# Two transformer layers on eight cores: row maxima subtracted by TensorE in layer 1's cross attention, first loads split over two queues, and a new order of steps

## The chip, the cores and the metric

The kernel runs on all 8 cores of one Trainium2 chip. Two cores share one of the 4 batch elements; each computes layer 0 for all 256 tokens of it and layer 1 for its own 128 query rows. The metric is the device time in microseconds of the slowest core.

## What is computed

Two layers follow each other. Each has self attention, cross attention to a context of 64 keys, and an MLP, each behind a LayerNorm and with a residual. The width is 128 and there are 16 heads, of 8 dimensions in layer 0 and 64 in layer 1. Cut to what matters:

```python
def layer0(x, context):                      # HD = 8, scale 8 ** -0.5
    h = layernorm(x, ln1); x = x + mha(h, h)        # ph "sa0"
    h = layernorm(x, ln2); x = x + mha(h, context)  # ph "ca0"
    h = layernorm(x, ln3)
    return x + gelu(h @ w1.T + b1) @ w2.T + b2      # ph "ff0"

def layer1(x, context):                      # D_HEAD = 64, scale 64 ** -0.5
    x = attn(ln(x, 1), ln(x, 1)) + x                # ph "sa1"
    x = attn(ln(x, 2), context) + x                 # ph "ca1"
    a, gate = split(ln(x, 3) @ Wp + bp)             # ph "ff1"
    return a * gelu(gate) @ Wf + bf + x
```

All attention is softmax over the keys of `q @ k.T * scale`, with the values applied to the probabilities.

## The kernel before

One string, `ORDER`, lists steps in the order in which every engine goes through them. A step is a token such as `T` or `s1` under a phase (`sa0:`, `ca0:`, `ff0:`, `sa1:`, `ca1:`, `ff1:`; `pre:` for work that depends on weights and context alone, and for `hot`). The n-th appearance of a token in a phase is its step n, so T(1) is the second transpose. TensorE (PE), VectorE (DVE) and ScalarE (ACT) each walk through the whole list and take the part of each step that is theirs. So the list sets each engine's row of instructions, and an instruction that waits holds back all that stand behind it on its engine. GpSimd (POOL) has an order of its own, written out phase by phase.

PE writes to a ring of PSUM banks (8 at first, 7 from the step w2 of ff0 on), in the order of the list; a step waits until the engine that reads the bank's former content has taken it (`bank_full`, `bank_taken`).

The steps of which the prediction speaks:

- Start. SP issues x, wq0, wv0, twice ct, kv0, rows, wb, kv1, wc and wd on its queue (L305 to L315); ACT issues vec and wk0 on its own (L668, L669). PE first runs 9 matmuls of zeros (`WARM`, L344). `ln` (DVE L841, L843, L845), POOL's `rstd` (L955) and `nm` (DVE L848, output z) are a LayerNorm; `T` transposes z (PE L352) and DVE scales it to h (L888). `hot` is two filler matmuls of zeros whose result nobody reads (L546). ACT copies wq0 and wk0 to `dense` (L679). `bd` (L363) makes biases. `q0`, `k0` (L358) and `v0` (L369, needs wv0) are the projections.
- Layer 0's self attention. `b0` (L381) makes scores with queries on the rows, of which DVE takes the maxima (L867). `c0` (L393) makes them again with keys on the rows; `e0` (L403) subtracts the maxima on PE, by a matmul with the identity, and ACT takes the exponentials (L698). `pv0` (L416), `o0`, `oT` and `wo0` finish it. `ck0` (L454, L455) projects the context and needs ct and kv0.
- Layer 0's cross attention. `q0c` (L494), `n0` (PE L501 and DVE's maxima, L893), `s0` (L509), `x0` (L515, evicted by ACT as `augc`, L725), `a0` (L524, then ACT's exponentials, L734), `pvc0` (L428). Both `n0` are followed by two maxima of DVE each. a0(0) needs s0 and x0(0), a0(1) needs x0(1).
- Work that depends on weights or context: `cv1` (L470, ACT evicts it, L774 and L775), `qk` (L574, needs wc), `g1` (L488), `vw` (L480). It can stand wherever a bank is free. POOL splits wv1, part of wc, into `wvh` and `wvl` (L1005, L1007); this stands in POOL's row ahead of the first `rstd` of ca0.
- The MLP of layer 0: `w1` (L551), `w2` (L562). Layer 1's self attention: `split`, `t1` (L583), `v1` and `r1` (both L333), `n1` (DVE's reciprocals; POOL divides, L1015, for six of eight pairs), `x1` (L608), `pv1` (L620), `wo1` (L643).
- Layer 1's cross attention. `s1` (L533) makes one PSUM bank of scores for 4 heads, [128 queries, 4 x 64 keys]. For row block 0 (`ACT_ROWS`) DVE takes the negated maxima (L899) and ACT does the exponential with the maximum as its bias, one head at a time, with the sum beside it (L718). For row blocks 1 to 3 DVE takes the maxima (L901), subtracts them from the scores into SBUF (`less`, which is the space of kp; L903) and so frees the bank, and ACT does one exponential over all 4 heads (L722). `nr` is DVE's sum (L912) and reciprocal (L914). POOL multiplies for blocks 0 to 2 (L1021) and DVE for block 3 (L917). `pT` (L540) transposes the probabilities, and `pvc1` (L631) applies vw.
- ff1: `wp` (L653) and `w2` (L562), then the output is stored.

## Time and profile before

| what | us |
|---|---|
| median of 2 runs | 100.04 (100.0 and 100.09) |
| the profiled execution, its own time | 99.78 |
| its span on the slowest core, core 5 | 98.0 |
| spans of the 8 cores | 96.4 to 98.0 |
| busy on core 5: PE, DVE, ACT, POOL | 86.0, 54.1, 52.2, 32.1 |

The profile is of one execution, and the span goes from the first to the last instruction of a core. "idle before" in a row, in brackets, is the time that the engine waited ahead of that instruction and what released it. Matmuls overlap, and their ends are modelled. A matmul in full fp32 is listed as two instructions. Line numbers are those of the kernel before.

### The profile page before, as it was taken

Reading aid. Unit: us, or ns where it says so; the run is one execution under the profiler, and the core shown is the slowest. Engines: PE = TensorE matmul, PEld = TensorE weight load, DVE = VectorE, ACT = ScalarE, POOL = GpSimd, SP = SyncE. Lnnn points to the kernel's source line nnn. Section 1 sums busy time; section 2 is a strip of 40 time slices with the busy share of each in tenths; the row PEclk is TensorE's granted clock in tenths of the full one; section 3 lists DMA queues with packets and bytes.
Section 4 is the critical chain, followed back from the end, with each engine's and each line's share of the span. In section 5 each row is a group of like instructions: output and inputs, shape, how many; then the busy total and the mean of one; then the engine's idle time right before and its main releaser. Section 6 shows DMA issues by size and latency. Waiting matters only on the chain.

```text
span 98.0 us, 2069 instructions; the slowest of 8 cores (96.4 to 98.0 us)
## 1 busy us (share of the span) xinstructions
PE 86.0 (88%) x757; PEld 70.0 (71%) x757; DVE 54.1 (55%) x151; ACT 52.2 (53%) x139; POOL 32.1 (33%) x54
## 2 busy tenths in 40 slices
...
DMA packets 2056, 7.24 MB, mean 74 GB/s; under 512 B 416, under 2 KB 1152, under 8 KB 1664
## 3 DMA queue, kind: packets, MB, share of 16 engines
...
q8 instruction: 6, 0.10, 0.4%
...
## 4 chain that ended last, share of the span: by engine, by line
PE 66%; DVE 10%; DMA 8%; ACT 6%; POOL 4%; issue 3%; SPq 0%; ACTq 0%
PE bank L333 9%; DMA wa<-wa_in 8%; PE bank L393 4%; PE bank L416 4%; PE bank L620 4%; PE bank L403 4%; PE bank L583 4%; PE bank L608 4%; POOL rstd L955 3%; PE bank L562 3%; PE bank L381 3%; PE bank L653 2%; PE bank L643 2%; PE bank L631 2%; PE bank L551 2%
## 5 line engine op out<-in xcount | busy, mean ns | idle before, releaser
L955 POOL TENSOR_TENSOR rstd<-ve,minus_half 128x1 f32<-128x1 f32 x10 | 5.5, 550 | 34.5 <-DVE ve L845 34.3
L867 DVE TENSOR_REDUCE mx<-bank 128x2 fp32r<-128x512 f32 x16 | 9.9, 685 | 2.3 <-PE bank L381 2.0
L698 ACT ACTIVATE probs<-bank 128x512 f32<-128x512 f32 x16 | 8.3, 604 | 4.7 <-PE bank L403 4.6
L841 DVE BATCH_NORM_STATS2 stats<-bank 128x6 f32<-128x128 f32 x8 | 2.4, 296 | 11.9 <-PE bank L562 4.6
L704 ACT ACTIVATE pn<-bank,less 128x256 f32<-128x256 f32 x16 | 7.4, 479 | 2.7 <-DVE less L920 2.7
L1015 POOL TENSOR_TENSOR pn<-pn,rden 128x512 f32<-128x512 f32 x6 | 6.1, 1040 | 7.0 <-DVE rden L924 7.0
L546 PE MATMUL bank<-blank 128*128 128x256 f32 x36 | 6.7, 309 | 0.0
L832 DVE RECIPROCAL rden<-bank 128x8 f32<-128x8 f32 (+1 forms) x6 | 1.3, 223 | 9.5 <-PE bank L436 9.3
L963 POOL TENSOR_TENSOR xb<-x,rows 128x128 f32<-128x128 f32 x9 | 4.0, 460 | 7.2 <-DVE x L881 7.1
...
L546 PEld LDWEIGHTS bank<-blank 128*128 128x128 f32 x36 | 5.4, 202 | 0.5 <-issue 0.2
L920 DVE TENSOR_REDUCE less<-bank 128x2 f32<-128x512 f32 x8 | 5.5, 688 | 0.4 <-PE bank L333 0.2
L933 DVE COPY probs<-bank 128x512 f32<-128x512 f32 x8 | 5.4, 681 | 0.4 <-PE bank L608 0.4
L344 PE MATMUL bank<-blank 128*128 128x512 f32 x9 | 4.2, 646 | 1.5 <-DVE blank L837 1.5
L352 PE MATMUL bank<-vec,z 128*128 128x128 f32 x10 | 3.2, 319 | 2.0 <-DVE z L848 1.8
L393 PE MATMUL bank<-qf,kp 32*128 32x256 f32 x64 | 4.6, 400 | 0.4 <-issue 0.4
L333 PE MATMUL bank<-hh,th 128*128 128x256 f32 x16 | 4.8, 302 | 0.0
L403 PE MATMUL bank<-identr,mx 128*128 128x256 f32 x32 | 4.8, 292 | 0.0
L403 PEld LDWEIGHTS bank<-identr,mx 128*128 128x128 f32 x32 | 4.0, 188 | 1.1 <-issue 1.0
L608 PE MATMUL bank<-vec,pn 128*128 128x128 f32 x32 | 4.7, 276 | 0.0
L888 DVE TENSOR_SCALAR h<-bank,vec 128x128 f32<-128x128 f32 x10 | 4.1, 406 | 0.9 <-PE bank L352 0.8
L333 PE MATMUL bank<-hh,tl 128*128 128x256 f32 x16 | 4.5, 283 | 0.0
...
## 6 DMA issues: line engine op xcount, KB each, us to landing
...
x<-x_in SPq DMA_DIRECT2D x1, 128.0 KB, 3.4
```

Source lines behind the costliest of these rows:

```text
L333: ins = pe.matmul(dst, a[p], b[q], start=start and n == 0, stop=stop and n == 2)
L393: pe.matmul(ps[:, k * TOK:(k + 1) * TOK], kp[r, i, tile(k)], qf[r, :], start=k == 0, stop=False, tile_position=(R * g, 0), skip_group_chec ...
L403: ins = pe.matmul(bank[b][:].rearrange("p (k q) -> p k q", k=QT)[:, :, tile(q)], mx0[:, q, i, g:g + 1].broadcast_to([P, P]), identr[:].uns ...
L546: pe.matmul(ps[:, 0:TOK], blank[:, 0:P], blank[:, 0:TOK], start=True, stop=True)
L608: ins = pe.transpose(ps[:, tile(QT * g + t)], pn[:, i % NP, g, tile(t)], ident)
L698: act.activation(probs[:, slot_of[(*step, g)], :], ps[:], ACT.Exp, scale=SCALE0).then_inc(done, 1)
L704: ins = act.activation(pn[:, i % NP, g, :], ps[:, g * TOK:(g + 1) * TOK], ACT.Exp, bias=less1[:, n:n + 1], accum_out=rsum1[:, n:n + 1])
L867: dve.tensor_reduce(mx0[:, :, n, 2 * half + g], ps[:].rearrange("p (q k) -> p q k", q=QT), AX_X, ALU.max, negate=True).then_inc(done, 1)
L920: dve.tensor_reduce(less1[:, 2 * i:2 * i + 2], ps[:].rearrange("p (g k) -> p g k", g=2), AX_X, ALU.max, negate=True).then_inc(less1_set, 1)
L933: dve.tensor_copy(probs[:, slot_of[(*step, 0)], :], ps[:]).then_inc(done, 1)
L955: pool.tensor_tensor(rstd[:, i:i + 1], ve[:, i:i + 1], minus_half[:], ALU.pow).then_inc(rstd_set, 1)
L1015: pool.tensor_tensor(p, p, spread(rden1[:, 2 * i:2 * i + 2], TOK), ALU.mult).then_inc(pool_normed, 1)
```

## The change

Three things change, and the diff has all of them but the new `ORDER`, of which two lines stand here.

1. Layer 1's cross attention. For row blocks 1 to 3 (`ADDED_ROWS`) DVE takes the negated maxima only, as fp32r (`mxr`), and the scores stay in their bank. A new step `a1` has PE add the negated maxima to the bank by a matmul with the identity, and ACT reads the bank for its exponential. DVE's three subtractions are gone.
2. Loads. SP issues x in two halves, each with a semaphore of its own, and then waits until the first weights have landed before it issues wv0 and all the others. ACT issues vec and then wq0 and wk0 as one load of 512 KB.
3. The steps stand in a new order.

```diff
-ACT_ROWS = (0,)
+ACT_ROWS, ADDED_ROWS = (0,), (1, 2, 3)
 ORDER = """
...
-up T s1 s1 s1 nr s1 pre: vw ca1: pT pT pvc1 nr pT pT pvc1 pvc1 pvc1 nr pre: hot hot ca1: nr ff1: ln pre: hot ff1: nm T
...
+wo1 ca1: up sa1: wo1 pre: vw ca1: T s1 s1 s1 s1 a1 a1 a1 nr nr pT pT nr nr ff1: ln ca1: pvc1 pT pT pvc1 pvc1 pvc1 pre:
...
-        mxq = sb("mxq", [P, 4, 4])
-        less = kp
+        mxq, mxr = sb("mxq", [P, 4, 4]), sb("mxr", [P, 4, 4], F32R)
...
         @block.sync
         def _(sp):
-            sp.dma_start(x[:], x_in.rearrange("(t p) d -> p t d", p=P)).then_inc(x_loaded, 16)
-            sp.dma_start(w("wq0", 0, 4 * P), wa_in[:, WA_AT["wq0"]:WA_AT["wq0"] + 4 * P]).then_inc(wq0_loaded, 16)
+            for t in range(QT):
+                sp.dma_start(x[:, t, :], x_in[tile(t), :]).then_inc(x_loaded[t], 16)
+            sp.wait_ge(wqk0_loaded, 16)
             sp.dma_start(w("wv0", 0, D), wa_in[:, WA_AT["wv0"]:WA_AT["wv0"] + D]).then_inc(wv0_loaded, 16)
             for twice in range(2):
                 sp.dma_start(ct[:, twice, :], ctx_in).then_inc(ctx_loaded, 16)
...
-                    pe.matmul(ps[:, 0:TOK], h[:, 0:P], g1[:, i * TOK:(i + 1) * TOK], start=True, stop=True).then_inc(full, 1)
+                    pe.matmul(ps[:, 0:TOK], h[:, 0:P], g1[:, i * TOK:(i + 1) * TOK], start=True, stop=i in ACT_ROWS, skip_group_check=True).then_inc(full, 1)
+                elif kind == "a1":
+
+                    row = ADDED_ROWS[i]
+                    pe.wait_ge(mxq_set, s1_nth["s1", ph, row] + 1)
+                    b, _ = banks.use[("s1", ph, row), 0]
+                    pe.matmul(bank[b][:, 0:TOK], identr[:], mxr[:, row, :].unsqueeze(2).broadcast_to([P, 4, KEYS]), start=False, stop=True,
+                              skip_group_check=True).then_inc(less_max, 1)
...
             act.dma_start(vec[:], vec_in).then_inc(vec_loaded, 16)
-            act.dma_start(w("wk0", 0, 4 * P), wa_in[:, WA_AT["wk0"]:WA_AT["wk0"] + 4 * P]).then_inc(wk0_loaded, 16)
+            act.dma_start(wa[:, 0:WA_AT["wv0"]], wa_in[:, 0:WA_AT["wv0"]]).then_inc(wqk0_loaded, 16)
...
-            for a, (name, loaded) in enumerate((("wq0", wq0_loaded), ("wk0", wk0_loaded))):
-                act.wait_ge(loaded, 16)
+            act.wait_ge(wqk0_loaded, 16)
+            for a, name in enumerate(("wq0", "wk0")):
...
-                    act.wait_ge(*taken(step))
-                    act.activation(pq[:, n, :], less[:, n, :], ACT.Exp).then_inc(pq_set, 1)
...
+                elif kind == "a1":
+                    row = ADDED_ROWS[i]
+                    act.wait_ge(less_max, i + 1)
+                    b, _ = banks.use[("s1", ph, row), 0]
+                    act.activation(pq[:, s1_nth["s1", ph, row], :], bank[b][:, 0:TOK], ACT.Exp).then_inc(bank_taken[b], 1)
...
                 if ph == "sa0":
-                    dve.wait_ge(x_loaded, 16)
+                    dve.wait_ge(x_loaded[t], 16)
...
-                    dve.tensor_reduce(mxq[:, n, :], src, AX_X, ALU.max).then_inc(mxq_set, 1)
-                    dve.wait_ge(mxq_set, n + 1)
-                    dve.tensor_tensor(less[:, n, :].rearrange("p (h k) -> p h k", h=4), src, spread(mxq[:, n, :], KEYS), ALU.subtract).then_inc(done, 1)
+                    dst = mxq[:, n, :] if i in ACT_ROWS else mxr[:, i, :]
+                    dve.tensor_reduce(dst, src, AX_X, ALU.max, negate=True).then_inc(mxq_set, 1)
```

At the start, the new order drops the filler ahead of T(0) and has one more behind T(1).

PE's row in layer 0's cross attention, from q0c (L494) to pvc0 (L428), before the change:

```order
L494 MATMUL bank<-h,wb 128x128 x2
L501 MATMUL bank<-kxh,qch 128x512 x4
L509 MATMUL bank<-qc,kx 128x256 x8
L515 MATMUL bank<-identr,mxc 128x128
L546 MATMUL bank<-blank 128x256 x2
L524 MATMUL bank<-augc,maskx 128x128 x8
L515 MATMUL bank<-identr,mxc 128x128
L546 MATMUL bank<-blank 128x256 x4
L524 MATMUL bank<-augc,maskx 128x128 x8
L428 MATMUL bank<-probs,vb 32x128 x8
```

The same place after it, where L502 is n0, L471 cv1, L516 x0, L510 s0, L525 a0 and L554 the filler:

```order
L502 MATMUL bank<-kxh,qch 128x512 x2
L471 MATMUL bank<-ct,kv 128x64 x8
L502 MATMUL bank<-kxh,qch 128x512 x2
L516 MATMUL bank<-identr,mxc 128x128
L510 MATMUL bank<-qc,kx 128x256 x8
L525 MATMUL bank<-augc,maskx 128x128 x8
L554 MATMUL bank<-blank 128x256 x2
L516 MATMUL bank<-identr,mxc 128x128
L554 MATMUL bank<-blank 128x256 x4
L525 MATMUL bank<-augc,maskx 128x128 x8
L554 MATMUL bank<-blank 128x256 x6
L429 MATMUL bank<-probs,vb 32x128 x16
```

cv1 has moved in between the two n0, x0(0) ahead of s0, and both pvc0 behind the last fillers.

PE's row from the gap ahead of the MLP to t1, before the change (L470 cv1, L352 T, L574 qk, L551 w1, L339 and L562 w2, L583 t1):

```order
L470 MATMUL bank<-ct,kv 128x64 x8
L352 MATMUL bank<-vec,z 128x128 x2
L574 MATMUL bank<-wc 128x128 x8
L551 MATMUL bank<-h,wb 128x256 x4
L339 MATMUL bank<-xb,vec 128x128 x2
L562 MATMUL bank<-wb,gT 128x128 x8
L574 MATMUL bank<-wc 128x128 x8
L546 MATMUL bank<-blank 128x256 x2
L352 MATMUL bank<-vec,z 128x128 x2
L583 MATMUL bank<-h,wqk 128x128 x8
```

And after it (L489 is g1, L353 T, L559 w1, L340 and L570 w2, L582 qk, L591 t1):

```order
L489 MATMUL bank<-kb,kv 128x128 x8
L353 MATMUL bank<-vec,z 128x128 x2
L559 MATMUL bank<-h,wb 128x256 x4
L340 MATMUL bank<-xb,vec 128x128 x2
L570 MATMUL bank<-wb,gT 128x128 x8
L582 MATMUL bank<-wc 128x128 x16
L353 MATMUL bank<-vec,z 128x128 x2
L591 MATMUL bank<-h,wqk 128x128 x12
```

g1 stands where cv1 was, and qk(0) has moved from ahead of w1 to behind w2. vw (L480, now L481) has moved to where g1 was, between the last wo1 and T of ca1.

DVE's row in layer 1's cross attention before the change (L899, L901 maxima, L903 subtraction, L912 sum, L914 reciprocal):

```order
L899 TENSOR_REDUCE mxq<-bank 128x4
L901 TENSOR_REDUCE mxq<-bank 128x4
L903 TENSOR_TENSOR kp<-bank,mxq 128x256
L901 TENSOR_REDUCE mxq<-bank 128x4
L903 TENSOR_TENSOR kp<-bank,mxq 128x256
L914 RECIPROCAL rrow<-rsum 128x4
L901 TENSOR_REDUCE mxq<-bank 128x4
L903 TENSOR_TENSOR kp<-bank,mxq 128x256
L912 TENSOR_REDUCE rsum<-v 128x4
```

And after it:

```order
L907 TENSOR_REDUCE mxq<-bank 128x4
L907 TENSOR_REDUCE mxr<-bank 128x4 x3
L916 RECIPROCAL rrow<-rsum 128x4
L914 TENSOR_REDUCE rsum<-v 128x4
L916 RECIPROCAL rrow<-rsum 128x4
```

The three subtractions are gone, and all four maxima stand ahead of the first reciprocal.

## Rows read from the trace of the kernel before

**Rows 1.** The page's engines: busy us (share of the span) and instructions.
```profile
PE 86.0 (88%) x757; PEld 70.0 (71%) x757; DVE 54.1 (55%) x151; ACT 52.2 (53%) x139; POOL 32.1 (33%) x54
```

**Rows 2.** Span of two cores, and core 0 in time order: start, us, engine, line.
```profile
core 0: 97.2 us, clock 1.000
...
core 5: 98.0 us, clock 1.000
...
8.34 1.10 PE L358 MATMUL bank<-h,dense 128*128 128x256 f32 x4 [0.55 <-ACT dense L679]
```

**Rows 3.** Core 5 in time order, the start.
```profile
8.62 0.51 ACT L679 ACTIVATE dense<-wa 128x128 f32<-128x128 f32 x2 [4.14 <-DMA wa<-wa_in]
...
9.07 1.10 PE L358 MATMUL bank<-h,dense 128*128 128x256 f32 x4 [1.50 <-ACT dense L679]
...
10.01 0.61 PE L369 MATMUL bank<-wa,h 128*128 128x128 f32 x4
...
10.88 0.74 PE L381 MATMUL bank<-kph,qh 32*128 32x256 f32 x8 [0.26 <-ACT kph L693]
```

**Rows 4.** Windows of core 5; last columns: granted clock, DMA share, GB/s.
```profile
4.00:4.75 0.75, 0.75 (x3) 0.56 (x3) 0.52 (x3) 0.48 (x2) 0.00 (x0) 1.00 0.09 3
4.75:5.75 1.00, 1.00 (x5) 0.80 (x3) 0.80 (x5) 0.00 (x0) 0.74 (x2) 1.00 0.66 217
5.75:6.75 1.00, 1.00 (x9) 0.80 (x8) 0.81 (x3) 0.00 (x0) 0.35 (x1) 1.00 0.99 305
```

**Rows 5.** Core 5 in time order, PE in layer 0's cross attention.
```profile
35.24 1.25 PE L501 MATMUL bank<-kxh,qch 128*128 128x512 f32 x4
36.42 1.15 PE L509 MATMUL bank<-qc,kx 32*128 32x256 f32 x16
...
38.29 0.44 PE L524 MATMUL bank<-augc,maskx 32*128 32x128 f32 x8
```

**Rows 6.** Core 5 in time order, PE round the MLP of layer 0.
```profile
45.43 1.90 PE L470 MATMUL bank<-ct,kv 96*128 96x64 f32 x16
47.16 0.75 PE L352 MATMUL bank<-vec,z 128*128 128x128 f32 x2
47.84 1.16 PE L574 MATMUL bank<-wc 64*128 64x128 f32 x16
...
51.21 1.95 PE L562 MATMUL bank<-wb,gT 128*128 128x128 f32 x16
...
55.96 2.05 PE L583 MATMUL bank<-h,wqk 128*128 128x128 f32 x16
```

**Rows 7.** Core 5 in time order, layer 1's cross attention on DVE, POOL and PE.
```profile
84.42 0.42 DVE L903 TENSOR_TENSOR kp<-bank,mxq 128x256 f32<-128x256 f32 x1
84.77 0.41 DVE L912 TENSOR_REDUCE rsum<-v 128x4 f32<-128x256 f32 x1
...
85.46 1.18 POOL L1021 TENSOR_TENSOR v<-v,rrow 128x256 f32<-128x256 f32 x2 [0.69 <-DVE rrow L914]
...
87.58 1.58 PE L631 MATMUL bank<-vw,probs 128*128 128x128 f32 x12
```

**Rows 8.** Core 6 in time order, the start.
```profile
6.02 0.55 ACT L679 ACTIVATE dense<-wa 128x128 f32<-128x128 f32 x2 [2.12 <-DMA wa<-wa_in]
6.05 0.27 PE L352 MATMUL bank<-vec,z 128*128 128x128 f32 x1
...
6.83 1.13 PE L358 MATMUL bank<-h,dense 128*128 128x256 f32 x4
```

**Rows 9.** DMA issues of core 5: KB, us from issue to landing.
```profile
x<-x_in SPq DMA_DIRECT2D x1, 128.0 KB, 3.4
...
out<-x SPq DMA_DIRECT2D x1, 64.0 KB, 1.6
```

**Rows 10.** Core 5 in time order, POOL from the landing of wc.
```profile
23.90 1.04 POOL L1005 CAST wvh<-wc 128x1024 fp32r<-128x1024 f32 x1 [1.63 <-DMA wc<-wc_in]
...
32.14 1.16 POOL L955 TENSOR_TENSOR rstd<-ve,minus_half 128x1 f32<-128x1 f32 x2 [4.72 <-DVE ve L845]
```

More of the change, by code:

```diff
@@ L87 @@
 ORDER = """
-pre: hot sa0: ln ln nm nm T pre: hot hot sa0: T pre: hot hot sa0: bd q0 k0 v0 v0 b0 b0 c0 b0 e0 b0 b0 pre: ck0 sa0: c0
-e0 b0 pv0 b0 b0 pv0 c0 e0 c0 e0 o0 o0 pv0 pv0 o0 o0 ca0: ln ln sa0: oT oT wo0 ca0: nm sa0: wo0 pre: ck1 ca0: nm T pre:
-hot ca0: T up q0c up q0c n0 n0 s0 x0 pre: hot ca0: a0 x0 pre: hot hot ca0: a0 pvc0 pre: hot hot hot ca0: pvc0 o0 o0
-ff0: ln ln nm ca0: oT ff0: nm ca0: oT ff0: up ca0: wo0 wo0 pre: cv1 ff0: T up T sa1: ln pre: qk ff0: w1 w1 sa1: ln
-ff0: w1 sa1: nm ff0: w1 w2 pre: qk hot sa1: nm T split T split up up t1 t1 v1 r1 r1 r1 r1 n1 n1 n1 t1 n1 t1 v1 x1 v1
-v1 r1 x1 r1 n1 x1 r1 n1 x1 r1 n1 pv1 x1 pv1 n1 x1 x1 wo1 x1 pv1 pv1 wo1 ca1: ln sa1: wo1 ca1: nm sa1: wo1 pre: g1 ca1:
-up T s1 s1 s1 nr s1 pre: vw ca1: pT pT pvc1 nr pT pT pvc1 pvc1 pvc1 nr pre: hot hot ca1: nr ff1: ln pre: hot ff1: nm T
-pre: hot ff1: up pre: hot ff1: wp wp wp wp w2
+sa0: ln ln nm nm T pre: hot hot sa0: T pre: hot hot hot sa0: bd q0 k0 v0 v0 b0 b0 c0 e0 b0 pre: ck0 sa0: b0 c0 b0 e0
+b0 pv0 b0 c0 b0 e0 pv0 c0 e0 o0 o0 pv0 pv0 o0 o0 ca0: ln ln nm sa0: oT pre: hot sa0: oT wo0 ca0: nm sa0: wo0 pre: ck1
+ca0: T pre: hot ca0: T up up pre: hot ca0: q0c q0c n0 pre: cv1 ca0: n0 x0 s0 a0 pre: hot ca0: x0 pre: hot hot ca0: a0
+pre: hot hot hot ca0: pvc0 pvc0 o0 o0 ff0: ln ca0: oT ff0: ln ca0: oT ff0: nm ca0: wo0 wo0 ff0: nm pre: g1 ff0: T T w1
+w1 up up sa1: ln ff0: w1 sa1: ln nm nm ff0: w1 w2 pre: qk qk sa1: T T split t1 t1 t1 split up v1 t1 v1 r1 r1 n1 r1 v1
+up n1 r1 n1 v1 x1 n1 r1 x1 r1 x1 r1 n1 x1 r1 n1 pv1 pv1 n1 x1 wo1 n1 x1 wo1 x1 x1 ca1: ln sa1: pv1 ca1: nm sa1: pv1
+wo1 ca1: up sa1: wo1 pre: vw ca1: T s1 s1 s1 s1 a1 a1 a1 nr nr pT pT nr nr ff1: ln ca1: pvc1 pT pT pvc1 pvc1 pvc1 pre:
+hot hot ff1: nm pre: hot hot ff1: T up pre: hot ff1: wp wp wp wp w2
 """
@@ L235, in build @@
         sums = bank[RING]
-        x_loaded, vec_loaded, rows_loaded = sem("x_loaded"), sem("vec_loaded"), sem("rows_loaded")
-        wq0_loaded, wk0_loaded, wv0_loaded = sem("wq0_loaded"), sem("wk0_loaded"), sem("wv0_loaded")
+        x_loaded = [sem(f"x_loaded{t}") for t in range(QT)]
+        vec_loaded, rows_loaded = sem("vec_loaded"), sem("rows_loaded")
+        wqk0_loaded, wv0_loaded = sem("wqk0_loaded"), sem("wv0_loaded")
         wb_loaded, wc_loaded, wd_loaded = sem("wb_loaded"), sem("wc_loaded"), sem("wd_loaded")
```

29 lines of the change are left out of this document (11 added, 18 removed).

## The prediction

> **What bounds the kernel.** I read the page's table of engines first [rows 1]: TensorE is busy for 88% of the span, so time can only go where PE waits, or where work stands in its row ahead of what others wait for. Next the spans of the cores, beside the start of the first projection, q0 (L358) [rows 2, 3]. Core 0 starts q0 at 8.34 and ends at 97.2; core 5, the slowest, starts at 9.07 and ends at 98.0. From q0 to the end both take 88.9 us, at a granted clock of 1.000. So the slowest core is slowest because of its start, and a microsecond won or lost anywhere after it counts in full.
>
> Then the start on core 5 in time order [rows 3]. What holds it is one load: ACT's copy `dense` waits 4.14 us for `wa` and runs at 8.62, q0 follows at 9.07, the values v0 at 10.01 and the first scores b0 at 10.88. The windows [rows 4] show how that load comes: almost nothing moves from 4.0 to 4.75 us, then 217 and 305 GB/s.
>
> Last I read three later stretches in time order: layer 0's cross attention [rows 5], the gaps round the MLP of layer 0, where PE waits for a LayerNorm [rows 6], and layer 1's cross attention [rows 7].
>
> **The start: −1.1.** Removed: wq0 and wk0 as two loads, with wv0, ct, kv0, rows and all the rest issued right behind them. Added: x in two halves, one 512 KB load for both weights, and a wait on SP for that load, with nine issues (wv0, twice ct, kv0, rows, wb, kv1, wc, wd) queued behind it.
> When does the 512 KB load land (call it L)? I estimate that some 90 KB of weights went before the gap. At 217 GB/s for 1 us and then 305, the other 430 KB are through 1.7 us after 4.75, at 6.45, and 6.7 with the completion. The ends are 6.0, when core 6 had both halves [rows 8], and 8.6, core 5's own landing. I take 6.7: only the small transfers fall away, and for the gap I see no cause that the change removes.
> By the weights q0 could start at L + 0.45 = 7.15 (8.62 to 9.07 is that step). The other road to q0 is T(1) and what follows it. Core 6 has T(1) at 6.05 and q0 at 6.83, 0.78 later [rows 8]. One more pair of filler matmuls there makes that about 1.0, and I assume a T(1) half a microsecond later where x comes late. So q0 at 7.5, against 9.07.
> But b0 stands behind v0 in PE's row, and v0 needs wv0, which SP now issues only at L + 0.05 = 6.75. Its 64 KB take between 1.6 us (the output store, also 64 KB, alone) and 3.4 us (x, 128 KB, beside vec) [rows 9]. I take 2.4, in between, since four small loads follow it: it lands at 9.15, v0 takes 0.6, and b0 starts at 9.8 instead of 10.88. Without that wait b0 would follow q0 by 1.81, at 9.3. So −1.1, with −1.8 (L at 6.2 and wv0 in 1.6) and 0 (L at 7.8) as the ends.
> The Trainium skill, "DMA: Bandwidth & Descriptors", section "Anatomy of one DMA — SWDGE (gpsimd) path", fits a load as a fixed 2.0 us plus its bytes over 436 GB/s. That would be 2.15 us for wv0, b0 at 9.55 and a total 0.25 lower than mine. The fit is for the other issuing path, and the store's 1.6 us in this trace lies below it, so the rows are used.
> What is queued behind wv0 starts about 2.5 us later than now. ck0 needs kv0 at about 13.5; issued near 8.2 it is covered even at x's 3.4 us. wb, kv1 and wd are needed much later. The narrow one is wc, rival 4.
>
> **Layer 0's self attention: +0.1.** The same matmuls in another order, and PE is the bound. Moving e0(0) ahead of b0(2) gives ACT its exponentials about 0.4 earlier and leaves DVE without a maximum for some 0.9 us, which it can afford. Ends −0.3 and +0.4.
>
> **Layer 0's cross attention: +1.35.** cv1 (L470, 1.8 us) comes from the gap ahead of the MLP to a place between n0(0) and n0(1). Take n0(0) at N = 35.24. Today both n0 are out at N + 1.2, s0 (1.15) fills the wait for DVE, and a0(0) is at N + 3.05 [rows 5]. After the change PE alone needs 0.6 + 1.8 + 0.6 + 0.3 + 1.1 before a0(0) (n0, cv1, n0, x0, s0): N + 4.4. DVE's second pair of maxima then ends about there too, so cv1 hides behind nothing. From a0(0) on the chain is as now, and ACT is its bound. The ends are +0.5, if PE overlaps the passes more than the row shows, and +1.8.
>
> **The gaps round the MLP: −0.55 and +0.2.** g1 (1.8 us) takes cv1's place ahead of T(0): no change. qk(0) (L574, 1.1 us) leaves its place between T(1) and w1. It ends near 48.9 and w1 follows. T(1) ends at 47.91 [rows 6], h(1) takes 0.4, and DVE no longer copies x between the two h, so w1 can start at 48.4: −0.55. Both qk now stand in the gap after w2, 2.2 us. w2 ends at 53.16 and t1 begins 2.8 later today; with T(0) held back by qk until 2.2 and h(0) behind it about 3.0: +0.2. vw moves into the gap where g1 was, of equal length: 0.
> From t1 to the last wo1 PE works back to back and keeps all its matmuls. Four t1 and four v1 now stand before x1(0), and POOL's first normalised pair has by my count 0.4 us to spare; I put 0 here, and +0.5 as the end.
>
> **Layer 1's cross attention: −1.0.** Today [rows 7] DVE makes four maxima and three subtractions of 0.42 each, and the first sum starts at 84.77. Without the subtractions the last maximum ends at 83.6. PE adds three matmuls of about 0.35, each ready before ACT, which works on row 0 until 83.6. ACT's three further exponentials follow one another until 85.0, and the evictions of vw are out of its way. Row 1's sum comes at 84.15 and its product on POOL is done at 85.4, not 86.1; POOL's last product ends at 86.0, DVE's own at 86.35. pT(2) starts at 86.1 and the last pvc1 ends near 88.15; today it ends at 89.16. Ends −0.5 (PE's new matmul is late each time) and −1.2. In ff1 one filler pair fewer stands ahead of wp, which waits for h anyway: 0.
>
> **Sum.** −1.1 + 0.1 + 1.35 − 0.55 + 0.2 − 1.0 = −1.0. The profiled execution took 99.78 us (span 98.0, 1.78 around it), 0.26 under the median of 100.04. 99.78 − 1.0 = 98.8 us, 1.2% under the median.
>
> **Rivals.**
> (1) The held-back loads eat the gain at the start: L near 7.6, or wv0 in 3.4. For it: early transfers are slow, and uneven between cores [rows 3, 8]. Against it: the 512 KB have the engines to themselves. b0 starts near 10.9 as now, and the sum is +0.1: 99.9 us.
> (2) cv1 costs little because PE would have idled: the term falls from 1.35 to 0.3. For it: DVE's four maxima take some 2.5 us in which x0(1) waits. Against it: s0 fills that wait today. 97.7 us.
> (3) Levelled cores: L about 6.2 everywhere and wv0 in 1.6 put b0 at 9.1 on the slowest: −1.8 in place of −1.1, 98.1 us.
> (4) The other side, slower. POOL's row has wvh and wvl, 3.5 us from the landing of wc, ahead of the first rstd of ca0. Today wc lands at 23.9, POOL is free at 27.4 and then waits 4.72 us [rows 10]. The need comes 1.0 us earlier after the change, so the price begins when wc is over 3.7 us later, and the whole is slower than before from about 4.7. I expect 2 to 2.5. If wc comes 7.5 us later, PE stalls for 3.8: 102.6 us. Against it: no bytes are added, and the loads behind have long rows at a high rate.
> (5) The change does not do what it says: ACT, not DVE, holds layer 1's rows, and the subtraction on PE wins only 0.4: 99.4 us.
>
> **Chances.** Forecast 0.46, (1) 0.17, (2) 0.10, (3) 0.14, (4) 0.04, (5) 0.09. The range runs from 97.4 (a little under 2) to 100.2 (a little over 1). Two per cent, about what a measurement of this kernel can tell from no change, reaches down to 98.04. Under it lie (2), half of (3) and the forecast's tail: 0.25. Over 102.04 lies (4): 0.04. Within: 0.71.
>
> **What would show it.** Right: q0 at 7.3 to 7.7 on the slowest core, v0 waiting for wv0, and b0 near 9.8; PE on cv1 while DVE waits, and a0(0) over 4 us after n0(0); w1 within 1.0 us of T(1); from T of ca1 to the last pvc1 1.0 us less than now; POOL still waiting for DVE ahead of ca0's rstd. Wrong: a wait of PE for ct or kv0 at ck0, of POOL for wc that delays rstd, or for pn at the first x1; a0(0) still 3.1 after n0(0); spans of the cores as far apart as today.

## The result, and the profile after the change

The changed kernel takes 101.18 us in the median of 40 runs, the kernel before 100.04 in 39. The ratio is 1.0069, 95% interval 1.0044 to 1.0094; a ratio compares only the fast executions (within 1.5% of the kernel's fastest, and neither half of the chip over 1% longer than the other at a lower granted clock), a median takes all. So the change made the kernel slower by 0.7%, within the 2% that count as the same, where 1.2% faster was forecast. And 101.18 us lies above the stated range of 97.4 to 100.2. Its profiled execution took 100.63 us, with a span of 98.8.

The page of the changed kernel: engines, the second line of its chain that ended last, and two DMA issues (KB, us from issue to landing).

```profile
PE 86.5 (88%) x762; PEld 71.6 (72%) x762; DVE 54.0 (55%) x148; ACT 52.5 (53%) x139; POOL 32.1 (32%) x54
...
DMA wc<-wc_in 19%; DMA wa<-wa_in 6%; ACT pn L712 5%; POOL rstd L957 4%; PE bank L591 4%; DVE less L922 3%; PE bank L570 3%; PE bank L651 2%; POOL wvl L1009 2%; PE bank L334 2%; DVE z L856 2%; PE bank L661 2%; PE bank L559 2%; PE bank L471 2%; PE bank L628 2%
...
wc<-wc_in SPq DMA_DIRECT2D x1, 1536.0 KB, 18.5
...
x<-x_in SPq DMA_DIRECT2D x2, 64.0 KB, 3.6
```

The engines' shares are those of before [rows 1] and tell nothing. The chain does: 19% of it is the landing of wc. The spans of the cores have moved apart:

```profile
core 1: 96.1 us, clock 1.000
...
core 5: 98.2 us, clock 1.000
...
core 7: 98.8 us, clock 0.981
```

They were 96.4 to 98.0 [rows 2], they are 96.1 to 98.8. To find what differs, I cut each core's timeline at marks that both kernels have: the first b0, the first LayerNorm instruction (LN) of each phase, its first T, n0, a0, t1, s1. Where the table has one number, the cores agree to 0.1 us, but for core 6 before (8.23 from a0(0) to LN of ff0, and 88.5 from b0 to the end), of which more at the end.

| stage | before | after | forecast | measured |
|---|---|---|---|---|
| first b0 to LN of ca0 | 20.46 | 19.81 | +0.1 | −0.65 |
| LN to T(0) of ca0 | 1.98 | 1.98; cores 1, 3, 7: 2.96, 3.92, 3.27 | 0 | 0, or up to +1.94 |
| n0(0) to a0(0) | 3.06 | 4.11 (core 7: 4.81) | +1.35 | +1.05 |
| a0(0) to LN of ff0 | 6.84 | 6.76 | 0 | −0.08 |
| T(0) of ff0 to LN of sa1 | 6.03 | 5.47 | −0.55 | −0.56 |
| LN of sa1 to t1 | 2.76 | 2.76 | +0.2 | 0 |
| t1 to LN of ca1 | 22.52 | 22.66 | 0 | +0.14 |
| s1 to LN of ff1 | 8.02 | 7.20 | −1.0 | −0.82 |
| first b0 to the end | 87.1 | 86.2; cores 1, 3, 7: 87.1, 88.0, 88.6 | +0.1 | −0.9, or up to +1.5 |
| first b0 starts at, mean of the cores | 9.7 | 10.6 | | +0.9 |
| the same, on the latest core | 10.9 | 12.0 | −1.1 | +1.1 |

So three things happened. What stands behind the first b0, the new order and the maxima on PE together, was a microsecond better than forecast, the start two microseconds worse, and on three cores the wait for wc took that gain or more.

**The start.** Core 5 after the change in time order, the same stretch as [rows 3]:

```profile
0.74 0.85 SPq L306 DMA_DIRECT2D x<-x_in  x2
1.17 0.45 ACTq L677 DMA_DIRECT2D wa<-wa_in  x1
...
3.02 0.29 DVE L849 BATCH_NORM_STATS2 stats<-x 128x6 f32<-128x128 f32 x1 [1.61 <-DMA x<-x_in]
...
5.86 0.29 DVE L849 BATCH_NORM_STATS2 stats<-x 128x6 f32<-128x128 f32 x1 [2.14 <-DMA x<-x_in]
...
6.69 0.51 ACT L687 ACTIVATE dense<-wa 128x128 f32<-128x128 f32 x2 [2.94 <-DMA wa<-wa_in]
...
6.98 0.45 PE L353 MATMUL bank<-vec,z 128*128 128x128 f32 x1 [1.32 <-DVE z L856]
...
8.15 1.63 PE L554 MATMUL bank<-blank 128*128 128x256 f32 x6
...
9.86 1.38 PE L359 MATMUL bank<-h,dense 128*128 128x256 f32 x4
...
11.94 0.50 PE L382 MATMUL bank<-kph,qh 32*128 32x256 f32 x4 [0.26 <-ACT kph L701]
```

The 512 KB are there at 6.69, as forecast. But DVE has the second half of x only at 5.86, 2.84 us behind the first, and both transposes wait for it (`ln ln nm nm` stand ahead of T in the list): T(1) starts at 8.09, q0 at 9.86. In the kernel before, both statistics run by 4.8 on this core. The windows (last column GB/s) show the DMA engines nearly idle from 5 us, while all later loads are held back:

```profile
4.00:5.00 1.00, 1.00 (x3) 0.75 (x3) 0.00 (x0) 0.00 (x0) 0.42 (x1) 1.00 0.85 234
5.00:6.00 1.00, 0.66 (x2) 0.00 (x0) 0.14 (x1) 0.00 (x0) 0.00 (x0) 1.00 0.16 62
```

**wc.** Core 7 in time order, first SP's issue of wc in the kernel before and then after the change, with what POOL does behind it:

```profile
5.02 0.59 SPq L314 DMA_DIRECT2D wc<-wc_in  x1
```

```profile
10.25 1.09 SPq L315 DMA_DIRECT2D wc<-wc_in  x1
...
28.81 1.04 POOL L1007 CAST wvh<-wc 128x1024 fp32r<-128x1024 f32 x1 [7.21 <-DMA wc<-wc_in]
...
29.93 2.34 POOL L1009 TENSOR_TENSOR wvl<-wc,wvh 128x1024 fp32r<-128x1024 f32 x1
...
32.23 1.07 POOL L957 TENSOR_TENSOR rstd<-ve,minus_half 128x1 f32<-128x1 f32 x2
```

wc is issued 5.2 us later and takes as long as before (18.5 against 18.1 on this core). The split of wv1 ends at 32.27, and `rstd` has no wait for DVE, where POOL waited 4.72 before on core 5 [rows 10]: the LayerNorm now waits for POOL. Over the cores wc is issued at 5.0 to 6.2 before and 9.5 to 10.4 after, 4.3 later in the mean, and takes 15.4 to 18.8 before and 14.6 to 18.7 after; `wvh` starts at 21.6 to 23.9 before and at 24.4 to 29.2 after, 4.4 later in the mean, 1.8 on the least and 7.4 on the worst core.

### The profile page after: what moved, and what is told of

Its sections match the earlier page's. It is cut to its first block, busy times and chain, and to the rows that moved or that the text cites. A ratio compares the mean times of both kernels' runs of the same rounds, so it can differ in the third digit from the quotient of the medians.

```text
span 98.8 us, 2077 instructions; the slowest of 8 cores (96.1 to 98.8 us)
## 1 busy us (share of the span) xinstructions
PE 86.5 (88%) x762; PEld 71.6 (72%) x762; DVE 54.0 (55%) x148; ACT 52.5 (53%) x139; POOL 32.1 (32%) x54
## 4 chain that ended last, share of the span: by engine, by line
PE 35%; DMA 25%; DVE 14%; ACT 9%; POOL 8%; issue 3%; SPq 3%; ACTq 0%
DMA wc<-wc_in 19%; DMA wa<-wa_in 6%; ACT pn L712 5%; POOL rstd L957 4%; PE bank L591 4%; DVE less L922 3%; PE bank L570 3%; PE bank L651 2%; POOL wvl L1009 2%; PE bank L334 2%; DVE z L856 2%; PE bank L661 2%; PE bank L559 2%; PE bank L471 2%; PE bank L628 2%
## 5 line engine op out<-in xcount | busy, mean ns | idle before, releaser
L849 DVE BATCH_NORM_STATS2 stats<-bank 128x6 f32<-128x128 f32 x8 | 2.4, 295 | 10.6 <-PE bank L570 3.9
L554 PE MATMUL bank<-blank 128*128 128x256 f32 x38 | 7.2, 312 | 0.0
L353 PE MATMUL bank<-vec,z 128*128 128x128 f32 x10 | 3.4, 335 | 3.4 <-DVE z L856 3.2
L554 PEld LDWEIGHTS bank<-blank 128*128 128x128 f32 x38 | 5.7, 205 | 0.1
L353 PEld LDWEIGHTS bank<-vec,z 128*128 128x128 f32 x10 | 1.4, 144 | 5.5 <-DVE z L856 3.6
L856 DVE TENSOR_SCALAR z<-bank,mv,rstd 128x128 f32<-128x128 f32 x8 | 3.3, 410 | 3.4 <-POOL rstd L957 3.2
## 6 DMA issues: line engine op xcount, KB each, us to landing
kv<-kv_in SPq DMA_DIRECT2D x1, 1536.0 KB, 14.6
wc<-wc_in SPq DMA_DIRECT2D x1, 1536.0 KB, 18.5
```

The lines of the kernel that those rows point to most:

```text
L554: pe.matmul(ps[:, 0:TOK], blank[:, 0:P], blank[:, 0:TOK], start=True, stop=True)
L856: dve.tensor_scalar(z[:, i, :], residual(ph, i), mv[:, i, 0:1], rstd[:, i:i + 1], ALU.subtract, ALU.mult).then_inc(z_set, 1)
```

## The experiments

A ratio is to the kernel before, with its 95% interval. "Stage" means a row of the table above.

**The loads alone, and all but the loads.** k1 is the changed kernel with the loads of before, so with the new order and the maxima on PE; k4 the kernel before with the new loads.

```diff
-            for t in range(QT):
-                sp.dma_start(x[:, t, :], x_in[tile(t), :]).then_inc(x_loaded[t], 16)
-            sp.wait_ge(wqk0_loaded, 16)
+            sp.dma_start(x[:], x_in.rearrange("(t p) d -> p t d", p=P)).then_inc(x_loaded, 16)
+            sp.dma_start(w("wq0", 0, 4 * P), wa_in[:, WA_AT["wq0"]:WA_AT["wq0"] + 4 * P]).then_inc(wq0_loaded, 16)
...
-            act.dma_start(wa[:, 0:WA_AT["wv0"]], wa_in[:, 0:WA_AT["wv0"]]).then_inc(wqk0_loaded, 16)
+            act.dma_start(w("wk0", 0, 4 * P), wa_in[:, WA_AT["wk0"]:WA_AT["wk0"] + 4 * P]).then_inc(wk0_loaded, 16)
```

> The changed kernel with the loads of the kernel before (x whole, wq0 on SP, wk0 on ACT, nothing held back); PE maxima and the new order stay. Theory A (the loads alone made it slower: x's second half comes late and wc comes late, while order and maxima gain 0.8 us after b0): b0 starts where it does before, POOL waits for DVE ahead of ca0's rstd on all cores, time 0.8 us below before (ratio 0.992). Theory B (order and maxima gain nothing over the whole chip): ratio 1.000 or more. Stage from the first b0 to the end on every core: 0.8 us shorter than before under A.

> The kernel before with the new loads alone. Theory A: b0 later by 0.9 us in the mean of the cores, wc later by 2 to 6 us, time 1.5 us above before (ratio 1.015). Theory B (the loads are harmless and the order costs): ratio 1.00 or below.

k1: 98.88 us, ratio 0.9885 (0.9815 to 0.9955). From b0 to the end it takes 86.2 on all eight cores. k4: 100.99 us, ratio 1.0114 (1.0056 to 1.0171); b0 starts at 9.2 to 11.9, and b0 to the end is the 87.1 of before on all but one core, LN to T(0) of ca0 1.98 on all. So order and maxima together gain 1.15% and the loads by themselves lose 1.1%. Added, these would be nothing; the changed kernel loses 0.7%. That difference lies within the intervals of the two, 0.7% and 0.6% to either side, and isn't shown to be the wait for wc. k4 hasn't this wait (`wvh` starts at up to 27.4 there, and the old order reaches ca0 0.65 us later), but k3, below, takes it away from the changed kernel and the time stays.

**What in the loads.** Four kernels, all from the changed one. In k2 x is one load again (first diff). In k3 the split of wv1 (second diff: the new first line moves the others, which stood under `if ph == "sa0":`) stands behind POOL's `rstd` and `xb` of ca0, and no longer ahead of them. k9 has both. k6 leaves SP's wait out (third diff).

```diff
-            for t in range(QT):
-                sp.dma_start(x[:, t, :], x_in[tile(t), :]).then_inc(x_loaded[t], 16)
+            sp.dma_start(x[:], x_in.rearrange("(t p) d -> p t d", p=P)).then_inc(x_loaded, 16)
```

```diff
+                if ph == "ca0":
                     pool.wait_ge(wc_loaded, 16)
                     weights = w("wv1", 0, H * HD1)
                     pool.tensor_copy(wvh[:], weights).then_inc(wv_split, 1)
                     pool.wait_ge(wv_split, 1)
                     pool.tensor_tensor(wvl[:], weights, wvh[:].bitcast(F32), ALU.subtract).then_inc(wv_split, 1)
```

```diff
-            sp.wait_ge(wqk0_loaded, 16)
```

> The changed kernel with x as one load of 128 KB on SP; the wait on SP and the 512 KB load stay. Theory A1 (x's second half is late because it is a second issue, which shares the engines with the 512 KB from its first byte): both tiles of x are there by 4.5 on most cores, T(1) about 1 us earlier, b0 near 9.6, time 0.7 us below the changed kernel where wc does not bind. Theory A2 (any x beside 512 KB with 4 KB rows on the other queue is late): the whole x lands at 5.0 to 5.8, no gain or a loss of 0.5 us, as T(0) is then late too.

> The changed kernel with POOL's split of wv1 (wvh, wvl) moved behind the rstd and the xb of ca0. Theory C (wc lands so late that POOL's split holds back ca0's rstd on some cores, which are then the slowest): from the first LayerNorm of ca0 to T(0) 2.0 us on every core, where three of eight have 2.9 to 3.9 in the changed kernel; time 0.6 to 1.3 us below the changed kernel. Rival: cores with a late start bind anyway, and the time falls by under 0.3 us.

> The changed kernel with x as one load and with POOL's split of wv1 behind ca0's rstd; the wait on SP and the 512 KB load stay. Theory A + C (the two costs of the loads are x's late second half and wc's lateness, and nothing else): b0 at 9.1 to 9.8 on every core, 2.0 us from the first LayerNorm of ca0 to T(0) on all, 86.2 us from b0 to the end, slowest span 96.0 or less, time 2% below before (97.7, ratio 0.98). Rival: v0's wait for wv0 or a late 512 KB takes what is won, ratio 0.99 or above as with the old loads.

> The changed kernel without SP's wait: x still in halves, wq0 and wk0 still one load of 512 KB on ACT, all others issued at once. If the wait delays wc: wc lands as before (22 to 24), no core waits on POOL in ca0. If x's second half is late because of the 512 KB beside it and not because of the wait: it still lands at 5 to 6 us. The 512 KB land 1 us later than with the wait. Time 0.5 us below the changed kernel by the first, and the same if the later landing of the weights takes it.

- k3: 100.27 us, ratio 1.0065 (1.0031 to 1.0098). The wait for wc is gone, b0 to the end is 86.1 to 86.4 on all cores, but the time is that of the changed kernel. Its two slowest cores (98.4 and 98.1; the others 96.2 to 96.7) are those where b0 starts at 12.2 and 12.0, behind a second half of x at 6.4 and 5.3.
- k2: median 100.69 us. Its executions took 98.22, 98.62, 102.76 and 103.82, and the ratio 0.987 (0.9784 to 0.9957) rests on the first two alone, so its time stays unclear; what it shows is in the rows. b0 starts at 9.1 to 10.0, both statistics run by 4.7. In the profiled one of 103.82 four cores wait for wc, LN to T(0) of ca0 taking up to 5.05.
- k9: 98.13 us, ratio 0.9887 (0.9842 to 0.9933), b0 at 9.2 to 10.1, b0 to the end 86.2 on every core, spans 95.3 to 96.4. Neither edit alone does this in every execution, both do (97.74 to 99.67 over ten).
- k6: 100.89 us, ratio 1.0108 (1.0054 to 1.0161). wc is in time again (`wvh` at 22.1 to 24.7), but the second half of x still comes at 5.2 to 6.7. So it isn't SP's wait that makes x late; and without the wait the weights are used as late as 10.2.

Core 7 of k9 in time order, where L847 is the statistics, L685 `dense`, L357 q0, L380 b0:

```profile
4.09 0.29 DVE L847 BATCH_NORM_STATS2 stats<-x 128x6 f32<-128x128 f32 x1 [2.69 <-DMA x<-x_in]
...
4.71 0.28 DVE L847 BATCH_NORM_STATS2 stats<-x 128x6 f32<-128x128 f32 x1
...
6.44 0.51 ACT L685 ACTIVATE dense<-wa 128x128 f32<-128x128 f32 x2 [2.02 <-DMA wa<-wa_in]
...
7.60 1.11 PE L357 MATMUL bank<-h,dense 128*128 128x256 f32 x4
...
9.53 0.68 PE L368 MATMUL bank<-wa,h 128*128 128x128 f32 x4 [0.82 <-DMA wa<-wa_in]
...
10.14 0.51 PE L380 MATMUL bank<-kph,qh 32*128 32x256 f32 x8
...
30.76 1.16 POOL L955 TENSOR_TENSOR rstd<-ve,minus_half 128x1 f32<-128x1 f32 x2 [9.89 <-DVE ve L851]
```

Here v0 does wait for wv0, as forecast (0.82), and b0 at 10.14 is still within the 8.7 to 10.9 of the kernel before. POOL waits for DVE at `rstd`, not for wc. Core 4 of k6, without SP's wait but with x in halves, has the two statistics 3.2 us apart:

```profile
3.33 0.29 DVE L848 BATCH_NORM_STATS2 stats<-x 128x6 f32<-128x128 f32 x1 [1.93 <-DMA x<-x_in]
...
6.52 0.29 DVE L848 BATCH_NORM_STATS2 stats<-x 128x6 f32<-128x128 f32 x1 [2.50 <-DMA x<-x_in]
```

**The fillers at the start.** On cores 4, 5 and 6 of the changed kernel q0 follows T(1) by 1.7 to 1.8 us where others have 1.0: the six filler matmuls take 1.63, above, and 0.96 on core 0. Where six take 1.63, they start about 0.21 us apart, elsewhere 0.12. The pace of 0.21 is that of PE's very first work: on core 5 the nine `WARM` matmuls, twice as wide, start at 1.5 to 5.0, so 0.44 apart. k5 takes one `hot` from behind T(1) and puts it at the head of the list, where DVE's and POOL's LayerNorm is what PE waits for.

```diff
-sa0: ln ln nm nm T pre: hot hot sa0: T pre: hot hot hot sa0: bd
+pre: hot sa0: ln ln nm nm T pre: hot hot sa0: T pre: hot hot sa0: bd
```

> The changed kernel, all its loads, with the filler pair ahead of T(0) again and two behind T(1) as before. Theory F (PE left idle ahead of a late T(0) runs its next matmuls at half the pace, 0.21 us apart instead of 0.12, which makes q0 1.8 us later than T(1) on some cores): with 0.4 us less idle time fewer cores show it, T(1) to q0 0.8 us on most; time up to 0.3 us below the changed kernel. Rival: no difference beyond 0.2 us, since x's second half decides.

100.23 us, ratio 1.0102 (1.0027 to 1.0177). T(1) to q0 takes 0.8 on seven cores and 1.0 on core 4; in the changed kernel it takes 1.0 to 1.8. Core 5, the four fillers between T(0) and T(1) and the four between T(1) and q0:

```profile
6.29 1.11 PE L554 MATMUL bank<-blank 128*128 128x256 f32 x4
...
7.27 0.72 PE L554 MATMUL bank<-blank 128*128 128x256 f32 x4
```

So the pace of 0.21 is not gone: on cores 4, 5 and 7 the four fillers between the transposes take 1.0 to 1.2, on the others 0.72. Those three have 0.17 us of idle time of PE at most ahead of T(0), and core 2 has 0.72 behind 1.06. Theory F, that idle time halves the pace, isn't borne out; what k5 shows is a shorter way from T(1) to q0 in its one profiled execution, with a filler pair fewer on it. b0 starts at 9.2 to 10.4, though x's second half still comes at 4.7 to 5.9. The total gains nothing from it: core 1 waits for wc (LN to T(0) 3.21) and has a span of 98.7, the others 95.3 to 96.6.

**The order of layer 0's self attention.** k11 is the kernel before with the new order from bd to pv0 of sa0 alone.

```diff
-b0 b0 c0 b0 e0 b0 b0 pre: ck0 sa0: c0 e0 b0 pv0 b0 b0 pv0 c0 e0 c0 e0 o0 o0
+b0 b0 c0 e0 b0 pre: ck0 sa0: b0 c0 b0 e0 b0 pv0 b0 c0 b0 e0 pv0 c0 e0 o0 o0
```

> The kernel before with the new order of layer 0's self attention alone. My count said +0.1 us for it, the profile of the changed kernel shows the stage from b0 to ca0's LayerNorm 0.65 shorter. Theory G (the order of b0, c0, e0 does it): 20.46 falls to 19.8, ratio 0.993. Rival (something else of the change, such as the filler between the oT): it stays within 0.2 of 20.46.

98.82 us, ratio 0.9889 (0.9813 to 0.9965). The stage takes 19.81 and all others what they took before, so by the rows this line gives 0.65 of the 0.9 us of order and maxima; the interval of the ratio is too wide to tell it from k1's. PE's rows of core 0 in the kernel before, two single b0 (L381) and a c0 (L393), each up to the row that follows it:

```profile
12.41 0.50 PE L381 MATMUL bank<-kph,qh 32*128 32x256 f32 x4
12.84 1.18 PE L403 MATMUL bank<-identr,mx 128*128 128x256 f32 x8
...
15.71 1.15 PE L393 MATMUL bank<-qf,kp 32*128 32x256 f32 x16
16.78 1.19 PE L403 MATMUL bank<-identr,mx 128*128 128x256 f32 x8
```

And b0, c0, b0 standing together on core 0 of k11:

```profile
14.45 0.38 PE L381 MATMUL bank<-kph,qh 32*128 32x256 f32 x2
14.46 0.48 PE L393 MATMUL bank<-qf,kp 32*128 32x256 f32 x2
...
15.45 0.39 PE L381 MATMUL bank<-kph,qh 32*128 32x256 f32 x2
15.50 0.38 PE L393 MATMUL bank<-qf,kp 32*128 32x256 f32 x2
...
15.88 1.17 PE L403 MATMUL bank<-identr,mx 128*128 128x256 f32 x8
```

Alone a b0 takes 0.43 of PE's row and a c0 1.07. The three together take 1.43, from 14.45 to 15.88, instead of 1.93: the matmuls of b0 and c0 begin 0.01 us apart, in different 32-row tiles, and run beside each other. The list of k11 has a second b0, c0, b0, which takes 1.51 (18.42 to 19.93); the kernel before has one pair b0, b0, which takes 0.44 (19.34 to 19.78) where two apart take 0.86. So k11 saves 0.50 and 0.42 and gives 0.42 back. A 0.15 us wait for a bank ahead of one b0 is gone as well, which makes the 0.65.

**Layer 1's cross attention.** k8 is the kernel before with the maxima on PE and vw left among these steps, behind a1. k12 is the kernel before with the whole new order, so with vw ahead of T, and the subtraction left on DVE. The first diff is k8 against before, the second k12 against after in the list.

```diff
-up T s1 s1 s1 nr s1 pre: vw ca1:
+up T s1 s1 s1 s1 a1 a1 a1 nr pre: vw ca1:
```

```diff
-s1 s1 s1 s1 a1 a1 a1 nr nr
+s1 s1 s1 s1 nr nr
```

> The kernel before with the maxima of row blocks 1 to 3 added by PE alone: old loads, old order but for s1 s1 s1 s1 a1 a1 a1 nr ahead of vw. Theory E (the gain of 0.82 us in ca1 comes from DVE's three subtractions): LayerNorm to LayerNorm in ca1 falls from 8.02 by 0.8, all other stages as before. Rival (the gain comes from vw leaving PE's and ACT's rows): it falls by under 0.4, since vw now stands ahead of pT.

> The kernel before (its loads, and DVE subtracting the maxima of row blocks 1 to 3) with the whole new order of steps, less the three a1. It differs from k1_old_loads by the subtraction alone. Theory S: the subtractions stood in the way once vw is gone from these rows. From s1 to the first LayerNorm instruction of ff1 this kernel then takes 7.7 to 8.0 us, against 7.20 with the maxima on PE, b0 to the end is 86.8 to 87.0, and the ratio to the kernel before is near 0.995. Theory V: the gain of 0.82 came from vw alone. Then that stretch takes 7.2 to 7.3, b0 to the end 86.2, and the ratio is 0.988 as with k1_old_loads. In both the sa0 stretch is 19.81 and the n0 to a0 stretch 4.1.

k8: 99.71 us, ratio 1.0024 (0.9972 to 1.0077); the stage takes 8.21. k12: 101.25 us, ratio 1.0147 (0.9998 to 1.0296); the stage takes 8.00 on core 0, whose granted clock stays 1.000. With before (8.02) and after (7.20) that is a square: the maxima on PE alone lose 0.2, the new order alone gains nothing, both gain 0.8. The two kernels k7 and k10, below, have the new order and the maxima on PE but vw behind a1 again, and take 8.2, so of the order it is vw's place that counts. Core 5 of the changed kernel, to be held against [rows 7]:

```profile
83.35 1.29 DVE L907 TENSOR_REDUCE mxr<-bank 128x4 fp32r<-128x256 f32 x3
...
85.03 1.91 POOL L1023 TENSOR_TENSOR v<-v,rrow 128x256 f32<-128x256 f32 x3 [3.02 <-DVE rrow L916]
...
87.81 1.58 PE L639 MATMUL bank<-vw,probs 128*128 128x128 f32 x12
```

On core 0 of k8 POOL's products start 2.81 us after s1 (79.63), as they do above (82.21 to 85.03). But PE is busy with vw (L479) when the first of the three is done, a third into POOL's 1.92, about 83.1:

```profile
82.33 1.95 PE L479 MATMUL bank<-wd,vb 128*128 128x128 f32 x16
...
82.44 1.92 POOL L1021 TENSOR_TENSOR v<-v,rrow 128x256 f32<-128x256 f32 x3 [3.01 <-DVE rrow L914]
...
84.12 0.60 PE L546 MATMUL bank<-vec,v 128*128 128x128 f32 x4
```

So pT starts 4.49 us after s1 in k8 and 3.49 in the changed kernel. In k12 nothing stands in PE's way, but DVE comes to its first reciprocal only behind the last subtraction, POOL starts 3.76 after s1 in place of 2.82, and pT 4.43 after it. PE waits 2.47 us, where the changed kernel fills 1.24 with a1 and waits 0.62 (rows of PE, first core 1, then core 0 of k12):

```profile
83.70 1.26 PE L540 MATMUL bank<-vec,v 128*128 128x128 f32 x4 [2.47 <-POOL v L1021]
```

```profile
86.26 1.01 PE L540 MATMUL bank<-vec,v 128*128 128x128 f32 x4 [2.47 <-POOL v L1021]
```

On the seven other cores of k12 the stage takes 9.06 to 9.57. The windows (the last three columns are granted clock, DMA share, GB/s) of core 1 and then of core 0, from the same point of the program, show why:

```profile
84.70:85.70 1.00, 1.00 (x7) 1.00 (x6) 0.37 (x1) 0.45 (x2) 0.09 (x1) 0.50 0.00 0
```

```profile
87.30:88.30 1.00, 1.00 (x11) 1.00 (x10) 0.33 (x1) 0.49 (x2) 0.04 (x1) 1.00 0.00 0
```

Behind that wait the granted clock is at 1.2 GHz on core 1 and at 2.4 on core 0. In one kernel, with one wait of equal length, it fell on seven cores of eight. Over its four executions 26 of 32 cores have a mean clock of 0.983 or less for the span. At the full clock, on core 0, b0 to the end takes 87.0, no more than the 87.1 of the kernel before.

**Where the fillers stand.** k7 is k1 with cv1 back in the gap of the MLP, g1 back in the gap ahead of T of ca1, and vw behind a1. k10 is k9 with the same three moves.

```diff
-ca0: q0c q0c n0 pre: cv1 ca0: n0 x0 s0 a0
+ca0: q0c q0c n0 n0 x0 s0 a0
-ff0: nm pre: g1 ff0: T T
+ff0: nm pre: cv1 ff0: T T
-pre: vw ca1: T s1 s1 s1 s1 a1 a1 a1 nr nr
+pre: g1 ca1: T s1 s1 s1 s1 a1 a1 a1 nr pre: vw ca1: nr
```

> The changed kernel with the old loads, and with cv1 back ahead of the MLP, g1 ahead of T of ca1 and vw behind the a1 steps. Theory D (cv1 between the two n0 costs 1.05 us, as nothing hides it): n0(0) to a0(0) falls from 4.11 to 3.1; vw, 1.8 us on PE and 1.2 on ACT, then delays pT by about 0.4 in ca1. From b0 to the end 85.6 (86.2 with the fillers of the change). Rival: vw among the pT costs all of it, 86.2 or more.

> The changed kernel with x as one load, POOL's split behind ca0's rstd, and cv1, g1 and vw placed as in the run with the fillers moved back. If the three costs add up: b0 at 9.1 to 9.8, no wait on wc, and from b0 to the end what the run with the fillers showed plus or minus 0.1; time some 2.5% below before. If the late loads also delay something else (wb, kv1 or rows), a PE wait on a load shows and less is won.

k7: 100.32 us, ratio 1.0079 (1.0033 to 1.0126). k10: 99.68 us, ratio 1.0056 (1.0011 to 1.0101). Both are worse than k1 and k9, by 1.9% and 1.7%. n0(0) to a0(0) takes 3.4 in place of 4.11, and s1 to LN of ff1 8.2 in place of 7.20, so 0.3 to 0.4 is lost by the rows: the gain of 0.7 from cv1 is real, but as the rival had it vw costs all of it, and the 85.6 of theory D is missed by 0.9. The larger loss is in single cores: T(0) of ff0 to LN of sa1 is 5.52 on most, and 7.19 to 7.21 on three of the eight in either kernel. On core 2 of k10 w1 (four matmuls, listed as 8, 1.99 us in the changed kernel) takes 3.46, with the granted clock at 0.50, that is at 1.2 GHz:

```profile
46.21 3.46 PE L557 MATMUL bank<-h,wb 128*128 128x256 f32 x8 [0.51 <-DVE h L894]
```

## Why the prediction was wrong, step by step

The step that failed is in the start: the term of −1.1 came out as +1.1, because x in two halves makes T(1) late, and the row of SP was taken to shift by 2.5 us where it shifts by 3.5 to 5.2, which brings in the wait for wc. On core 5 q0 was put at 7.5 with T(1) at about 6.5 (the 6.05 of core 6 and half a microsecond); T(1) came at 8.09, q0 1.77 behind it in place of 1.0, and b0 2.08 behind q0 in place of 2.3, at 11.94 in place of 9.8.

**The 512 KB (L = 6.7): right.** `dense` runs at 6.69 on core 5 and at 6.3 to 7.2 over the cores.

**T(1) half a microsecond later: this step failed, by 1.6 us.** The prediction took the second half of x for a small matter, since core 6 had x early [rows 8] and the weights were to be the late thing. The traces show x's first half used at 3.0 to 3.7 in the changed kernel and the second at 4.0 to 5.9 (4.6 to 6.4 in k3, 5.2 to 6.7 in k6). One load of both was used by 4.2 to 5.5 before and by 4.2 to 4.8 in k2 and k9. Whatever has x in halves beside the one load of 512 KB has it late (after, k3, k4, k5, k6), and what has it whole beside the same load hasn't (k2, k9). The Trainium skill, "DMA: Bandwidth & Descriptors", section "Queues, rings and completion order", says that each DMA engine takes turns, a packet at a time, between the rows of SP and ACT. By that rule a second small load of SP shares every turn with 512 KB of ACT. The trace agrees in direction, 2.84 us between two halves on core 5, but by that rule alone x whole would share its turns as well, and it isn't late. What differs besides is when it is issued: x whole at 0.74, ahead of ACT's load (1.20 in k9), and the second half in the same row of 0.85 us as the first, so at about 1.17 by estimate, together with ACT's (1.17). No run here has the halves without the 512 KB, or the second half well ahead of them, so why the second half is late stays open; that splitting x makes it late is shown.

**One more pair of fillers, about 0.2: too small by up to 0.8.** On cores 4, 5 and 6 the six fillers took 1.63 instead of 0.96. Core 7 had 0.96 behind an idle time of 0.94 us ahead of T(0), core 6 had 1.63 behind 0.65, so it isn't the length of that idle time that decides.

**wv0's wait and its 2.4 us: right in kind, and seldom the last.** Its 64 KB took 1.8 to 2.6 in the changed kernel and up to 3.0 in k9. The wait shows as 0.51 and 0.41 on cores 0 and 3 of the changed kernel, and on three cores of k9 (0.39, 0.82 and 1.04). On the other cores of the changed kernel PE came to v0 later than wv0 did.

**wc 2 to 2.5 us later, rival (4) at 0.04: mis-sized.** SP issued it 5.2 later on core 7 and 4.3 later in the mean, since its whole row moved: on core 7 wv0 was issued at 1.74 before and at 7.07 after, and the issues from there to wc follow one another as they did. wc took as long from issue to landing as before. The threshold of the rival, 3.7, was about right; the delay, 4.4 in the mean and up to 7.4, was wrong by a factor of two and more. It held up three of eight cores. With the split out of its way (k3, k9) it is gone.

**Layer 0's self attention, +0.1: wrong, −0.65.** "The same matmuls in another order, and PE is the bound" took the length of PE's row for fixed. It isn't where 32-row matmuls meet. The rows of k11 show three steps in 1.43 that take 1.93 apart. A net 0.50 of the 0.65 comes from that, the rest from a wait for a bank. The Trainium skill, "TensorE: Matmul & The Clock Gate", section "Part 3: Packing small matmuls — row/col tiling", says that matmuls on different row groups of the array run at the same time. The trace agrees, and by that rule the term would have had its sign.

**Layer 0's cross attention, +1.35: right in mechanism, measured +0.97 (+1.05 to a0(0) and −0.08 behind it).** PE's rows on core 5 after the change, against [rows 5]:

```profile
35.64 0.73 PE L502 MATMUL bank<-kxh,qch 128*128 128x512 f32 x2
36.21 1.90 PE L471 MATMUL bank<-ct,kv 96*128 96x64 f32 x16
37.91 0.71 PE L502 MATMUL bank<-kxh,qch 128*128 128x512 f32 x2
...
39.75 0.44 PE L525 MATMUL bank<-augc,maskx 32*128 32x128 f32 x8
```

a0(0) is 4.11 behind n0(0). x0(0) takes 0.15 of the row, not the 0.3 that was counted, n0 and cv1 a little less than counted. Rival (2), that cv1 costs little, is out.

**The gaps round the MLP: right**, −0.56 for −0.55; and 0 where +0.2 was put for both qk in one gap. From t1 to LN of ca1, put at 0, +0.14 was measured.

**Layer 1's cross attention, −1.0: near in size (−0.82), incomplete in cause.** The prediction gave the gain to DVE's three subtractions. k8 has them gone and gains nothing; k12 keeps them, has vw gone from the rows, and gains nothing either. The clause on vw, put in passing as ACT's evictions out of the way, was half of the mechanism, and it was PE's row that vw blocked. So the size is near because the change has both edits; the same count would have given the full gain to k8, which has none.

**The sum.** After b0 the forecast was +0.1 and the undisturbed cores show −0.9; the start was −1.1 on the slowest core and is +1.1. These two nearly cancel: core 5 takes 98.2 after and 98.0 before. Against the forecast the start misses by +2.2 and the rest by −1.0, which makes 1.2. The wait for wc adds 2.4 to core 7, part of it by a fall of the granted clock (0.981 for the span), and sets its span 0.6 above core 5's: 98.8 + 1.2 + 0.6 is the 100.6 of the profiled execution. Rival (1) came nearest to what happened, with another load as the late one.

**What stays open.** Why the fillers run at two paces while the windows give a granted clock of 1.00 for both; the lower pace is that of `WARM` at the start, so the open part is when a core leaves it. A longer gap of PE doesn't decide it alone, since in k3 six fillers take 0.96 behind 1.27 us (core 5) and 1.63 behind 0.80 (core 2). And what decides whether the granted clock falls: the same rows with the same waits kept it on some cores and lost it on others.
